# Summing squares over the hidden width: VectorE adds eight chunks, TensorE takes one product per tile

**Profile.** The page is one execution under the profiler, slowest core; times in us unless marked ns, Lnnn a source line. Parts: engine busy times, 40 slices in busy tenths (PEclk is TensorE's granted clock), DMA queues, the critical chain, the costliest instruction groups (busy, mean ns, idle before and its releaser), DMA issues. The chain is left out here.

```text
span 1202.6 us, 17442 instructions; the slowest of 8 cores (1189.2 to 1202.6 us)
## 1 busy us (share of the span) xinstructions
PE 1010.4 (84%) x6754; PEld 747.4 (62%) x6754; DVE 961.8 (80%) x959; ACT 677.3 (56%) x1113; POOL 846.5 (70%) x493
## 2 busy tenths in 40 slices
PE   4589979989998999899989989998999758878124
PEld 1256657767776776677667767776776536746112
DVE  4198899889989998998899799989979424545886
ACT  2775675687649756865785678559654114212223
POOL 0386799789879987998799789879997502311610
PEclk9788999999999999999999999999998958977566
DMA  5400050025012201410140013002200143000000
GB/s 139 141 1 1 19 176 1 1 89 158 1 34 91 89 1 37 141 37 1 37 175 1 16 61 136 19 3 91 85 10 1 44 130 126 36 1 2 0 0 18
DMA packets 39603, 64.61 MB, mean 54 GB/s; under 512 B 21600, under 2 KB 28512, under 8 KB 34784
## 3 DMA queue, kind: packets, MB, share of 16 engines
q1 hardware_dynamic: 39520, 63.49, 16.7%
HBM read 59.54 MB, written 3.93 MB: 53 GB/s over the span
## 5 line engine op out<-in xcount | busy, mean ns | idle before, releaser
L818 POOL TENSOR_TENSOR m_h<-m_h,m_c_b 128x1024 f32<-128x1024 f32 x256 | 604.9, 2387 | 103.9 <-DVE m_h L906 103.9
L906 DVE TENSOR_TENSOR_SCAN m_h<-m_dA,m_bu 128x1024 f32<-128x1024 f32 x256 | 571.8, 2271 | 29.2 <-PE m_bu L399 16.7
L657 ACT ACTIVATE m_dA<-m_delta,m_a_neg 128x504 f32<-128x504 f32 x512 | 334.7, 707 | 46.9 <-DVE m_h L906 46.9
L399 PE MATMUL m_bu<-m_diag,m_duT 64*128 64x256 f32 x2048 | 277.9, 403 | 53.4 <-DVE m_h L906 51.8
L420 PEld LDWEIGHTS m_y<-m_ident,m_h 128*128 128x128 f32 x2048 | 235.1, 144 | 80.0 <-issue 62.8
L420 PE MATMUL m_y<-m_ident,m_h 128*128 128x128 f32 x2048 | 277.5, 280 | 0.0
L399 PEld LDWEIGHTS m_bu<-m_diag,m_duT 64*128 64x128 f32 x2048 | 187.1, 190 | 114.5 <-DVE m_h L906 68.8
L837 POOL TENSOR_TENSOR m_diag<-m_ident,m_bT 128x1024 f32<-128x1024 f32 x32 | 65.4, 2044 | 19.3 <-ACT m_bT L701 19.3
L480 PE MATMUL m_bank_q<-m_w_in,m_xg 128*128 128x128 f32 x512 | 63.3, 277 | 1.8 <-DVE m_sz L955 1.8
L480 PEld LDWEIGHTS m_bank_q<-m_w_in,m_xg 128*128 128x128 f32 x512 | 60.2, 193 | 2.6 <-DVE m_sz L955 2.3
L564 PE MATMUL m_bank_q<-m_w_out,m_sz 128*128 128x256 f32 x256 | 60.4, 380 | 1.6 <-DVE m_xtok L964 0.9
(11 more groups left out here) (296 smaller groups left out, 1370.1 us busy)
## 6 DMA issues: line engine op xcount, KB each, us to landing
m_c_b<-c_scr SPq DMA_DIRECT2D x32, 1024.0 KB, 5.1
m_xg<-in_xT SPq DMA_DIRECT2D x32, 128.0 KB, 2.9
m_xtok<-in_x SPq DMA_DIRECT2D x8, 512.0 KB, 6.1
m_cg<-in_cT SPq DMA_DIRECT2D x8, 512.0 KB, 4.2
w_ternary<-m_tern_w SPq DMA_DIRECT2D x8, 256.0 KB, 3.2
t_w<-w_ternary SPq DMA_DIRECT2D x2, 1024.0 KB, 11.1
m_w_in<-in_w_in SPq DMA_DIRECT2D x2, 512.0 KB, 5.3
m_tern_w<-in_w_fc SPq DMA_DIRECT2D x4, 256.0 KB, 3.8
```

What stands on the lines that cost most here:

```text
L399: last = nc.tensor.matmul(out, duT[rows, k % 3, tau, :], diag[rows, (4 * j + nq) % DIAG_RING, tau], start=True, stop=True)
L657: nc.scalar.activation(dA[:, block_no % DA_RING, :, n, :, 1:], by_tile(delta[:, k % DELTA_RING, :])[:, :, :, 1:], ACT.Exp, scale=a_neg[:, ...
L818: nc.gpsimd.tensor_tensor(h[:, s % H_RING], h[:, s % H_RING], c_b[:, nq].rearrange("p n (h b t) -> p h b n t", h=2, t=P)[:, half], ALU.mul ...
L906: nc.vector.tensor_tensor_scan(h[:, s % H_RING].rearrange("p b n t -> p (b n t)"), dA[:, block_no % DA_RING, half * 2:half * 2 + 2].rearra ...
```

**Old kernel.**

- median of 3 runs: 1202.58 us (1201.28 to 1210.99)
- the profiled execution: its own time, its span: 1204.41 us, 1202.6 us
- PE busy over the span: 1010.4 us (84%)
- DVE busy: 961.8 us (80%)
- ACT busy: 677.3 us (56%)
- POOL busy: 846.5 us (70%)
- 1016.9 to 1035.0 us of the trace (two turns of the FFN): PE, DVE, ACT, POOL busy: 18.10, 8.62, 7.80, 4.25 us
- granted TensorE clock in those turns: 1.00

**Computes.**

```python
h = jnp.einsum('bsd,hd->bsh', x, w1)          # 256 -> 1024, ternary weights
h = jnp.square(jax.nn.relu(h))
ms = jnp.mean(jnp.square(h), axis=-1, keepdims=True)
hn = h * jax.lax.rsqrt(ms + eps)
y = jnp.einsum('bsh,dh->bsd', hn, w2)         # 1024 -> 256
x = _layernorm(x + y, axis=-1)
```

**Change tried.**

`sums[t] = sum over the eight chunks of sq` is now one tensor_reduce on VectorE per tile, with the chunk as the innermost axis of its input (a stride of 128 elements). TensorE sums `sums` over the partitions with one product. The reduction stands in VectorE's order behind the squares of the next tile and ahead of the scaling of the mean. The waits that guard the shared buffers are moved accordingly.

```diff
+        self.sums = sb("sums", [P, 2, P])
...
-                pe.wait_ge(self.sq_ready, 2 * q + 2)
+                pe.wait_ge(self.sums_ready, q + 1)
                 if q:
                     pe.wait_ge(self.ms_eps, q)
-                for c in range(CH):
-                    last = nc.tensor.matmul(b[0][:, q:q + 1], self.sq[:, par, c * P:(c + 1) * P], self.sh.one[:],
-                                            start=(c == 0), stop=(c == CH - 1))
+                last = nc.tensor.matmul(b[0][:, q:q + 1], self.sums[:, par], self.sh.one[:], start=True, stop=True)
                 last.then_inc(self.ms_ready, 1)
...
                     act.wait_ge(self.h_ready, 2 * q + half + 1)
                     if q >= 2:
-                        act.wait_ge(self.ms_ready, q - 1)
+                        act.wait_ge(self.sums_ready, q - 1)
                     nc.scalar.activation(self.r[:, par, part], b[1 + half], ACT.Relu).then_inc(self.relu_done, 1)
...
                     dve.wait_ge(self.relu_done, 2 * q + half + 1)
                     if q >= 2:
-                        dve.wait_ge(self.ms_ready, q - 1)
+                        dve.wait_ge(self.out_ready, q - 1)
                     nc.vector.tensor_tensor(self.h2[:, par, part], self.r[:, par, part], self.r[:, par, part], ALU.mult).then_inc(self.h2_ready, 1)
+            if output:
+                q, par = output
+
+                dve.wait_ge(self.sq_ready, 2 * q + 2)
+                if q >= 2:
+                    dve.wait_ge(self.ms_ready, q - 1)
+                nc.vector.tensor_reduce(self.sums[:, par], self.sq[:, par].rearrange("p (c t) -> p t c", t=P), AX.X, ALU.add).then_inc(self.sums_ready, 1)
```

More of the change, by code:

```diff
@@ L1289, in __init__ @@
         self.ms, self.hr = sb("ms", [P, NT]), sb("hr", [P, NT])
+        self.sums = sb("sums", [P, 2, P])
         sem = sh.sem
         (self.w1_in, self.w2_in, self.xT_ready, self.xT_copied, self.h_ready, self.relu_done, self.h2_ready, self.sq_ready,
-         self.ms_ready, self.ms_eps, self.hr_ready, self.out_ready) = [sem("t_" + n) for n in (
-             "w1_in w2_in xT_ready xT_copied h_ready relu_done h2_ready sq_ready ms_ready ms_eps hr_ready out_ready").split()]
+         self.sums_ready, self.ms_ready, self.ms_eps, self.hr_ready, self.out_ready) = [sem("t_" + n) for n in (
+             "w1_in w2_in xT_ready xT_copied h_ready relu_done h2_ready sq_ready sums_ready ms_ready ms_eps hr_ready out_ready").split()]
         self.ln = LayerNorm(nc, sh.ctx, sem, "t", sh.eps_ln, sh.mhalf, sh.s)
```

**Predicted.** The prediction took TensorE to bound the FFN stage: 5.8 us saved over four tiles, less 1.0 us of waiting at the last, gives 4.8 us, less 0.2 us for semaphore hops. Forecast 1198.0 us, range 1195.5 to 1201.8.

**After the run.** Change in run time: -0.44%.

The kernel after takes 1199.54 us (median of 20 runs; the lowest 1197.62), the kernel before 1204.90 us (median of 20). The ratio is 0.9956 with a 95% interval of 0.9937 to 0.9975: 5.3 us less, between 3.0 and 7.6.

A forecast was written before the change was run, and what follows sets the result against it.

The forecast's parts named there:

- the wait for the reduction: FFN stage, last tile: TensorE waits 1.0 us for the sum, so that tile gives only 0.5 us.
- the single products: FFN stage on TensorE: the one product left in each tile, put at 0.22 us.
- TensorE bounds the stage, and each tile carries 1.68 us of one-column products on the chain: FFN stage, four tiles: the chain of waits stays on TensorE without a gap; eight products per tile sum the squares.
- One product costs 0.22 us, so 1.46 us per tile go: FFN stage on TensorE: one product replaces eight, taking 5.8 us off four tiles if the sums are ready in time.
- The reduction takes about 1.23 us, like the maximum in attention: VectorE, FFN stage: added 128x1024 reduction, estimated from attention's maximum, which reads PSUM in order.
- the stride as a risk: VectorE's strided read: reduction some 3.5 us, 6.9 us open on the chain at three tiles against 4.6; kernel ends at 1204.9.
- It stands behind the squares of the next tile and is just in time for tiles 0 and 2, early for tile 1, late for tile 3: VectorE, FFN stage: tile 0's sums at 1020.31 against 1020.34 us, tile 2's at 1038.31 against 1038.58; only the last loses.
- The reduction does not disturb VectorE's other work: VectorE, FFN stage: the forecast counts no loss from delayed VectorE work, only TensorE's 1.0 us wait at the last tile.
- Everything behind shifts whole: After the FFN stage: all hangs on the last tile and moves by the stage's 4.8 us, less 0.2 us for semaphore hops.

**Why the prediction was right in the time and wrong in the stage.**

The forecast was 1198.0 us, in a range of 1195.5 to 1201.8, as a gain of 4.6 us on 1202.58; measured were 1199.54 us and a ratio of 0.9956, which is 5.3 us (3.0 to 7.6). The direction and the size hold, but the sum does not: the stage for which 4.8 us were forecast gave 2.46. Two of its terms were too small, the wait for the reduction (1.0 us forecast, 2.8 measured) and the single products (0.9 us for four, 1.4 measured), and what made up for them in the total was not forecast. That the total comes so close is luck.

- **TensorE bounds the stage, and each tile carries 1.68 us of one-column products on the chain.** Right. With one product and no reduction at all, the stretch from the first transposition of the FFN to that of attention fell from 43.27 to 36.92 us.
- **One product costs 0.22 us, so 1.46 us per tile go.** Right only where TensorE doesn't wait. The price came from another one-column product in the same chain, one of the weight quantisation. In the kernel with one product and no reduction it was 0.12 us, which gives 1.56 us per tile. In the kernel after it was 0.19 us at tile 1, and 0.38, 0.40 and 0.40 us at tiles 0, 2 and 3, where TensorE had just waited and the loading of its weights, the sums, no longer ran ahead beside the output products: 1.37 us for four tiles, not 0.88. This missing 0.5 us is the smaller error of the sum.
- **The reduction takes about 1.23 us, like the maximum in attention.** This is the term that failed most. It took 1.92 us, 0.7 us more. The row taken for it reads its 1024 values in order; the new one reads with a stride of 512 bytes. With only the order of reading changed, same size and same groups, it took 1.21 us, TensorE's waits fell from 2.8 to 0.9 us, and the stretch gave 4.66 us: nearly the forecast for the stage. The prediction had named the stride as a risk and gave its upper range to a reduction of some 2 us, which is what came; the time came out in the middle of the range all the same. The Trainium skill, "SBUF — State Buffer", in the note on cachelines under "Door 1: The DMA port swizzle", has 16-byte lines and a penalty for each access that crosses to a new line, so that up to four fp32 values apart is free. The trace agrees in direction: 1.21 us in order, 1.85 us at 64 bytes, 1.92 us at 512. That lines are the cause, and that a stride below 16 bytes is free, no run here shows. The Trainium skill, "VectorE: DVE Perf Modes", "The perf-mode tier table", puts `tensor_reduce` at the plain rate from SBUF as from PSUM; the trace agrees, 1.21 us from SBUF and 1.23 from PSUM, both in order.
- **It stands behind the squares of the next tile and is just in time for tiles 0 and 2, early for tile 1, late for tile 3.** Right in its order. But "just in time" had next to no margin (0.03 us at tile 0, 0.27 at tile 2), so of the 0.7 us by which the reduction was longer nearly all came onto the chain at tiles 0 and 3, and 0.4 us of it at tile 2: TensorE waited 0.87 us at tile 0 (0.67 to 1.0 on other cores), none at tile 1, 0.40 us at tile 2 and 1.56 us at tile 3, where 1.0 was forecast. The tiles gave 0.42, 1.50, 0.90 and -0.26 us.
- **The reduction does not disturb VectorE's other work.** Right: with the reduction added and the eight products kept, the stretch stayed at 43.27 us and the ratio was 1.0002 (0.9986 to 1.0018).
- **Everything behind shifts whole.** Not in these executions. In the two profiles compared, a core took 147.66 us from attention's start to its end, against 151.06 before, with no instruction changed there. Four of eight cores held the full granted clock from 16 to 50 us into attention, where seven of eight before went to and fro between 0.50 and 1.00. In a second pair of profiles that time was 150.3 us (median of the four cores at full clock in the FFN stage) against 150.90, so much of this was luck. What came outside the stage hid the mis-sized terms in the total.

The main cause of the measured outcome is the shorter chain on TensorE: seven of eight products gone, worth 6.35 us in the stage by themselves, of which the strided reduction of 1.92 us took 3.9 back, leaving 2.46 us. That is shown, core by core. Over 22 executions the mean span of the cores fell by 4.1 us (3.4 to 4.8), so about 1.6 us more lie outside the stage. A kernel with no gain in the stage (the reduction added, the eight products kept) showed 0.8 us (0.2 to 1.4) by the same measure. When attention's start alone was moved back by about 2.9 us, a core's median time from there to its end was 150.53 us in the one execution profiled; but the unchanged kernel after had 150.3 us in its second one, so this does not show what decides the clock. Whether the change brings that gain reliably or only changed the odds in these executions stays open, as does the difference of 1.2 us between the fall of the means and the 5.3 us of the slowest core.

**What to carry to other kernels.**

Work that is moved from the bounding engine to one with idle time can be free as load and still cost as latency, as here: find where the consumer stands when the moved work ends, and count every margin under the error of your estimate as gone. Take the duration of a new operation from a row with the same order of reading, not only the same size; where there is none, the range is the honest place for it. Take the price of the instruction behind a wait apart from its price in an unbroken run. And check a forecast stage by stage, because a total that comes out right may be one term too large and another gain from elsewhere.

**What the runs showed of the hardware.**

- VectorE's reduction of 128x1024 fp32 from SBUF takes 1.21 us when it reads in order, in 128 groups of eight or in 16 of 64 alike, 1.85 us with a stride of 64 bytes (16 groups of 64) and 1.92 us with 512 bytes (128 groups of eight).
- A one-column fp32 product that follows output products on TensorE takes 0.12 us of the chain as a single one, 1.68 us as eight. Where TensorE had waited 0.40 to 1.56 us for its operand, the single one took 0.38 to 0.40 us; its weight load then began with it instead of 0.21 us ahead.
- The same instructions of attention and what follows take up to 5 us more or less by the pattern of the granted clock: with the hold at full clock from 16 to 50 us behind attention's start a core's time from there to its end was 145.8 to 147.8 us in all kernels run, otherwise mostly 150 to 151.3, with patterns between (148.7 to 149.5, on cores of the kernel after, of the one whose reduction reads in order and of the one with the reduction alone). TensorE's pause ahead of it (idle for 5.7 us at its first transposition) and the fall of the clock 3 to 6 us before attention's start are in both kernels.
